# Splitting the norms and the first sort of a graph kernel in two, with a PSUM operand for the sorts' scans

## What was changed

The first sort makes its one-hots and running counts for each piece of columns by itself, and the second piece's count is joined to the first's through the shift. The large scans of the sorts take a zero in PSUM, broadcast, as second operand instead of the one-hots again. The column sums of the batch norm take in tiles that VectorE has added in pairs beforehand, 12 products instead of 25 for the mean and 21 instead of 25 for the squares. The second layer norm computes its statistics for tiles 0 to 14, starts the tile loop, and does the other ten in steps inside the loop. Wg is widened by eight columns, W_gat times att_src and att_dst, so that the loop's product gives all 24 columns of HT, and the four operations behind the loop fall away.

```diff
+HALF = 3 * PART
...
-            root(4, rstd[:, :], mv[:, :, 1])
+            root(4, rstd[:, 0:HALF], mv[:, 0:HALF, 1])
...
-            tiles_in_pairs(act, turned3)
+            for t in range(T):
+                turned3(t, t % 2)
+                if t == 9:
+                    root(5, rstd[:, HALF:T], mv[:, HALF:T, 1])
...
             pe.wait_ge(bn_go, 1)
-            for t in range(T):
-                last = mm(B[4][:, 0:D], ones[:, :], AG[:, t, :], start=(t == 0), stop=(t == T - 1))
+            for t in range(7):
+                mm(B[4][:, 0:D], ones[:, :], AG[:, t, :], start=(t == 0), stop=False)
+            pe.wait_ge(bn_go, 2)
+            for t in (0, 1, 2, 3, 8):
+                last = mm(B[4][:, 0:D], ones[:, :], SQ[:, t, :], start=False, stop=(t == 8))
             last.then_inc(bn_done, 1)
-            for t in range(T):
+            for t in range(HALF):
                 if t % PART == 0:
                     pe.wait_ge(act_bn, t // PART + 1)
-                n = P if t < T - 1 else LAST
-                last = mm(B[5][:, 0:D], ones[0:n, :], SQ[0:n, t, :], start=(t == 0), stop=(t == T - 1))
-            last.then_inc(bn_done, 1)
+                mm(B[5][:, 0:D], ones[:, :], SQ[:, t, :], start=(t == 0), stop=False)
+            pe.wait_ge(bn_go, 3 + PARTS_N)
+            for t in range(HALF, HALF + PART):
+                mm(B[5][:, 0:D], ones[:, :], SQ[:, t, :], start=False, stop=False)
+            mm(B[5][:, 0:D], ones[0:LAST, :], SQ[0:LAST, T - 1, :], start=False, stop=True).then_inc(bn_done, 1)
...
-                    last = mm(B[2 + b][:, 0:GH * NE], ring_t[b][:, k, :], Wg[:, k, :], start=(k == 0), stop=(k == KT - 1))
+                    last = mm(B[2 + b][:, 0:ROW2], ring_t[b][:, k, :], Wg[:, k, :], start=(k == 0), stop=(k == KT - 1))
...
+            zero = B[4][:, 511:512]
+            v(ve.memset(zero, 0.0))
...
-            for key in range(T):
-                v.go(ts(onehot[:, key * C1:(key + 1) * C1], K16[:, :], float(key), 0.0, ALU.is_equal, ALU.add, accum_out=count[:, key:key + 1]))
+            pieces = []
+            for first, last in STARTS:
+                w = last - first
+                is_key, upto_here = (r[:, T * first:T * last].rearrange("p (k c) -> p k c", c=w) for r in (onehot, counts))
+                pieces.append((first, last, is_key, upto_here, onehot[:, T * first:T * last], counts[:, T * first:T * last]))
+                for key in range(T):
+                    if first:
+                        v.go(ts(is_key[:, key, :], K16[:, first:last], float(key), 0.0, ALU.is_equal, ALU.add, accum_out=count[:, key:key + 1]))
+                    else:
+                        v.go(ts(is_key[:, key, :], K16[:, first:last], float(key), None, ALU.is_equal))
             v.join()
+
+            def cumulate(piece):
+                first, last, is_key, upto_here, flat, flat_upto = piece
+                v(scan(flat_upto, flat, zero.to_broadcast([P, T * (last - first)]), 0.0, ALU.add, ALU.max))
+
+            def before_key(piece):
+                first, last, is_key, upto_here, flat, flat_upto = piece
+                v.go(ve.memset(at_end[:, 0:1], 0.0))
+                v(cp(at_end[:, 1:T], upto_here[:, 0:T - 1, last - first - 1]))
+
+            cumulate(pieces[0])
+            before_key(pieces[0])
+            v(tt(shift, pieces[0][3][:, :, STARTS[0][1] - 1], at_end, ALU.subtract))
+            v(tt(count, count, shift, ALU.add))
             ve.sem_inc(cnt_ready, 1)
             v(stt(REC[:, 0:C1, 1], blk, -float(P), lo, ALU.mult, ALU.add))
-            v.go(scan(at_end, count, count, 0.0, ALU.add, ALU.max))
-            v(scan(counts[:, 0:T * C1], onehot[:, 0:T * C1], onehot[:, 0:T * C1], 0.0, ALU.add, ALU.max))
...
-            v(tt(shift, start, B[7][:, 0:T], ALU.add))
+            v(stt(shift, B[7][:, 0:T], -1.0, start, ALU.add, ALU.add))
             v(tt(shift, shift, at_end, ALU.subtract))
-            v(stt(shift, shift, -1.0, count, ALU.add, ALU.add))
             ve.wait_ge(recs_zeroed, 32)
-            for first, last in STARTS:
+            for piece in pieces:
+                first, last, is_key, upto_here, flat, flat_upto = piece
                 w = last - first
                 here = slice(first, last)
+                if first:
+                    v(tt(shift, shift, pieces[0][3][:, :, first - 1], ALU.add))
+                    cumulate(piece)
+                    before_key(piece)
+                    v(tt(shift, shift, at_end, ALU.subtract))
...
+            over_att = small[:, 0:KT * GH * NE].rearrange("p (k n) -> p k n", k=KT)
+            for i in range(2):
+                v(tt(over_att, Wg[:, :, 2 * GH:ROW2], attn_w[:, i, :].unsqueeze(1).to_broadcast([P, KT, GH * NE]), ALU.mult))
+                v(red(Wg[:, :, GH * i:GH * i + GH], over_att.rearrange("p k (h e) -> p k h e", e=NE), AX.X, ALU.add))
...
-                    v.go(scan(digits_upto[:, of], digit_is[:, of], digit_is[:, of], 0.0, ALU.add, ALU.max))
+                    v.go(scan(digits_upto[:, of], digit_is[:, of], zero.to_broadcast([P, some]), 0.0, ALU.add, ALU.max))
...
             ve.sem_inc(bn_go, 1)
+            v(tt(SQ[:, 0:9, :], AG[:, 7:16, :], AG[:, 16:25, :], ALU.add))
+            tt(SQ[:, 0:4, :], SQ[:, 0:4, :], SQ[:, 4:8, :], ALU.add).then_inc(bn_go, 1)
             ve.wait_ge(bn_done, 1)
...
+            ve.wait_ge(act_bn, PARTS_N)
+            upper = SQ[:, HALF:HALF + PART - 1, :]
+            tt(upper, upper, SQ[:, HALF + PART:T - 1, :], ALU.add).then_inc(bn_go, 1)
             ve.wait_ge(act_bn, PARTS_N + 1)
...
-            for n, ag, x1 in parts:
+            def add_part(n):
+                ag, x1 = parts[n][1:]
                 ve.wait_ge(act_bn, PARTS_N + 1 + n + 1)
-                v.go(tt(x1, x1, ag, ALU.add))
+                v(tt(x1, x1, ag, ALU.add))
+
+            def spread_of(t):
+                v.go(ve.bn_stats(st6[:, t, :], X[:, t, :]))
+
+            for n in range(HALF // PART):
+                add_part(n)
+                for t in range(PART * n, PART * n + PART):
+                    spread_of(t)
             v.join()
-
-
-            statistics(X, mv, 4)
-            reciprocal(4, rstd[:, :])
+            moments(mv, 4, 0, HALF)
+            reciprocal(4, rstd[:, 0:HALF])
+
+            def second_half():
+                for n in range(HALF // PART, PARTS_N):
+                    add_part(n)
+                    yield
+                    for t in range(PART * n, PART * n + PART):
+                        spread_of(t)
+                    yield
+                v.join()
+                moments(mv, 5, HALF, T)
+                yield
...
-                cp(HT[:, t, 2 * GH:ROW2], B[2 + b][:, 0:GH * NE]).then_inc(h_out, 1)
-            tiles_two_ahead(ve, center3, h_read)
+                cp(HT[:, t, :], B[2 + b][:, 0:ROW2]).then_inc(h_out, 1)
+            later = second_half()
+            center3(0, 0)
+            center3(1, 1)
+            for t in range(T):
+                if t < 8:
+                    next(later, None)
+                if t + 2 == HALF:
+                    reciprocal(5, rstd[:, HALF:T])
+                if t + 2 < T:
+                    center3(t + 2, t % 2)
+                h_read(t, t % 2)
...
-            for i in range(2):
-                v(tt(nodes2, HT[:, :, 2 * GH:ROW2], small_w(i), ALU.mult))
-                v(red(HT[:, :, GH * i:GH * i + GH], by_head(nodes2), AX.X, ALU.add))
             ve.sem_inc(tab2_ready, 1)
```

More of the change, by code:

```diff
@@ L263, in build @@
         Wc, bc = sb("Wc", [P, KT, QKVN]), sb("bc", [P, QKVN])
-        Wg = sb("Wg", [P, KT, GH * NE])
+        Wg = sb("Wg", [P, KT, ROW2])
         attn_w = sb("attn_w", [P, 5, GH * NE])
@@ L346, in build @@
                    (Wo[:, :, :], A["L0_mix_Wo"].rearrange("(k p) n -> p k n", p=P)),
-                   (Wg[:, :, :], A["L0_ffn_W_gat"].rearrange("(k p) n -> p k n", p=P))]
+                   (Wg[:, :, 2 * GH:ROW2], A["L0_ffn_W_gat"].rearrange("(k p) n -> p k n", p=P))]
         weights += [(rowv[:, i, :], A[n].partition_broadcast(P))
@@ L655, in _ @@
             for n, ag, sq in parts:
-                act.wait_ge(bn_go, 1 + n + 1)
+                act.wait_ge(bn_go, 2 + n + 1)
                 act.activation(sq, ag, ACT.Square).then_inc(act_bn, 1)
@@ L660, in _ @@
             for n, ag, sq in parts:
-                act.wait_ge(bn_go, 1 + PARTS_N + n + 1)
+                act.wait_ge(bn_go, 3 + PARTS_N + n + 1)
                 act.activation(ag, ag, ACT.Tanh).then_inc(act_bn, 1)
-            root(4, rstd[:, :], mv[:, :, 1])
+            root(4, rstd[:, 0:HALF], mv[:, 0:HALF, 1])
             def turned3(t, b):
@@ L722, in _ @@
                 act.activation(nexp, nexp, ACT.Exp).then_inc(node_done, 1)
-            root(5, gstat[:, :, 1], gstat[:, :, 1])
+            root(6, gstat[:, :, 1], gstat[:, :, 1])
             act.wait_ge(gate_go, 1)
@@ L1058, in _ @@
                     for q, key in enumerate(keys):
```

(14 more changed lines are left out.)

## The computation

```python
xn = _layernorm(x, axis=-1)
x = x + gnn(xn, src, dst, edge_weight, ...) + mix(xn[None], ...)[0]
x = x + ffn(_layernorm(x, axis=-1)[None], ..., edge_index)[0]
# gnn: support = x @ hamilton(weight); agg = segment_sum(edge_weight * support[dst], src)
#      mean, var over the nodes; tanh((agg - mean) * rsqrt(var + 1e-5) * gamma + beta)
# ffn: h = x @ W_gat; a_src = (h * att_src).sum(-1); a_dst = (h * att_dst).sum(-1)
#      leaky_relu(a_src[src] + a_dst[dst]), softmax over each node's edges, weighted sums of h
#      layer norm, mean over heads: scores; top 2 of 4 experts; out = sum of gate * mlp_e(x)
```

## Where the time went without the edit

| what | value |
|---|---|
| median of 3 runs | 1798.07 us (1796.13 to 1801.31) |
| the profiled execution | 1792.56 us, span 1790.8 us |
| GpSimd (POOL) | busy 1162.1 us (65%) |
| TensorE matmul (PE) | busy 1293.5 us (72%) |
| VectorE (DVE) | busy 1131.0 us (63%) |
| ScalarE (ACT) | busy 507.3 us (28%) |
| chain that ended last | POOL 44%, issue 17%, PE 17%, DVE 10%, DMA 8%, ACT 3% |
| its largest lines | POOL L518 22%, POOL L542 13%, PE L894 10%, DMA of L528 7% |

### Profiler output for the unedited kernel

The page is one execution under the profiler, slowest core; times in us unless marked ns, Lnnn a source line. Parts: engine busy times, 40 slices in busy tenths (PEclk is TensorE's granted clock), DMA queues, the critical chain, the costliest instruction groups (busy, mean ns, idle before and its releaser), DMA issues.

```text
span 1790.8 us, 19528 instructions
## 1 busy us (share of the span) xinstructions
PE 1293.5 (72%) x4711; PEld 790.1 (44%) x4711; DVE 1131.0 (63%) x3488; ACT 507.3 (28%) x985; POOL 1162.1 (65%) x1166
## 2 busy tenths in 40 slices
PE   0009882999993477777687777882799999998228
PEld 0007531555563234434344444662656666566113
DVE  7984538888993589999689899737500121122258
ACT  0005321222210333433334443313332332333111
POOL 2477777777777677777777777730077777777410
PEclk9999855999997579999679999666599999999655
DMA  5001200000000233333333333380012122222742
GB/s 150 6 2 43 88 2 2 2 2 3 3 2 2 79 100 98 103 100 98 89 101 100 104 101 103 94 143 2 0 35 57 45 70 46 59 59 66 222 108 72
DMA packets 103120, 114.55 MB, mean 64 GB/s; under 512 B 41814, under 2 KB 86388, under 8 KB 103028
## 3 DMA queue, kind: packets, MB, share of 16 engines
q0 software_dynamic: 43520, 62.08, 15.0%
q1 hardware_dynamic: 49436, 46.84, 8.1%
q10 hardware_dynamic: 10072, 4.58, 1.0%
HBM read 87.76 MB, written 25.65 MB: 63 GB/s over the span
## 4 chain that ended last, share of the span: by engine, by line
POOL 44%; issue 17%; PE 17%; DVE 10%; DMA 8%; ACT 3%; DVEq 1%; ACTq 0%; POOLq 0%; SPq 0%
POOL recs L518 22%; POOL RR L542 13%; PE bank L894 10%; DMA RT<-table,POSI 7%; POOL RT L528 6%; ACT RT L642 2%; PE bank L856 2%; DVE X L1658 2%; POOL firsts L534 1%; POOL RR L551 1%; DVE RR L1042 1%; PE bank L922 1%; PE bank L886 1%; PE bank L914 1%; PE bank L908 1%
## 5 line engine op out<-in xcount | busy, mean ns | idle before, releaser
L528 POOL DMA_INDIRECT RT<-table,POSI x440 | 457.5, 1040 | 140.7 <-PE bank L894 68.0
L518 POOL DMA_INDIRECT recs<-RS,POSI x392 | 397.5, 1014 | 178.3 <-issue 126.8
L894 PE MATMUL bank<-RT 128*128 128x256 f32 x880 | 345.9, 483 | 168.9 <-ACT RT L642 101.8
L642 ACT ACTIVATE RT<-RR,RS 128x128 f32<-128x128 f16 x440 | 229.9, 524 | 359.0 <-PE bank L894 357.2
L894 PEld LDWEIGHTS bank<-RT 128*128 128x128 f32 x880 | 158.8, 221 | 332.3 <-ACT RT L642 220.4
L542 POOL DMA_INDIRECT RR<-table,SRCSI x256 | 247.3, 966 | 81.2 <-issue 81.2
L1279 DVE TENSOR_SCALAR RR<-iota,K,VAL 128x256 f16<-128x256 f16 x516 | 186.9, 362 | 13.5 <-PE bank L856 12.0
L945 PE MATMUL bank<-XN,RQ 128*128 128x512 f32 (+1 forms) x448 | 181.5, 559 | 11.0 <-ACT RT L679 10.9
L1280 DVE TENSOR_SCALAR RR<-iota,K,KI 128x256 f16<-128x256 f16 x516 | 188.3, 365 | 0.0
L956 PE MATMUL bank<-RQ,RT 128*128 128x256 f32 x800 | 176.1, 379 | 0.0
L956 PEld LDWEIGHTS bank<-RQ,RT 128*128 128x128 f32 x800 | 151.8, 190 | 28.2 <-issue 8.6
(11 more groups left out here) (367 smaller groups left out, 1757.2 us busy)
## 6 DMA issues: line engine op xcount, KB each, us to landing
RT<-table,POSI POOLq DMA_INDIRECT x440, 2.8
recs<-RS,POSI POOLq DMA_INDIRECT x392, 2.1
y_dram<-ring_n SPq DMA_DIRECT2D x24, 256.0 KB, 2.2
y_dram<-ring_t SPq DMA_DIRECT2D x24, 256.0 KB, 2.2
RQ<-in_L_ffn_W SPq DMA_DIRECT2D x2, 2048.0 KB, 12.0
RR<-table,SRCSI POOLq DMA_INDIRECT x256, 2.4
RQ<-y_dram SPq DMA_DIRECT2D x8, 512.0 KB, 8.1
RR<-y_dram SPq DMA_DIRECT2D x8, 512.0 KB, 9.6
```

Source lines behind the costliest of these rows:

```text
L518: gp.indirect_dma_start(recs, at_index(POSI, c), REC[:, c, :], None).then_inc(scattered[h], 16)
L528: gp.indirect_dma_start(ROWS[j % 16], None, table1, at_index(POSI, j)).then_inc(slot[j % 16], 16)
L642: act.activation(SW[j % 8], of_chunk[j // BUNCH % 2][:, :, j % BUNCH], ACT.Copy, scale=REC[:, j:j + 1, 2]).then_inc(sw_ready, 1)
L894: mm(B[j // 2 % 4][:, 0:D], SW[j % 8], ROWS[j % 16], start=(j % 2 == 0), stop=(j % 2 == 1)).then_inc(seg_done, 1)
```

## Expected

Scatters, gathers and the norms between the graph layers were taken as the chain that ends last; -13.4 - 4.5 - 8 - 12.4 gave -38 us, taken as -36, so 1762 us, range 1746 to 1781.

## On the chip

Faster: a run takes 2.7% less time than it did.

The changed kernel took 1749.81 us (median; 1747.12 to 1754.78), the kernel before 1799.62 us beside it: a ratio of 0.9732, 95% interval 0.9714 to 0.975, so some 48 us less. The forecast was 1762 us. The two profiled executions lie closer together, 1790.8 and 1753.1 us of span: the one of before was quicker than its median, the one of after slower.

The account below looks back on a forecast made before the run.

Parts of the forecast that it names:

- its sum of 38.3: Whole kernel: first sort -13.4, first digit pass -4.5, gathers -8 and norms -12.4 us, written as -38 and taken as -36.
- The first sort, with only the first piece's scan ahead of the first scatter: Head of the scatters: 14.6 us of the 20.47 us scan leaves the chain, 1.2 us comes back, net -13.4 us.
- its condition that the scan left for later must not hold GpSimd: Under the scatters: a scan whose second operand lies in PSUM should not hold GpSimd, which keeps 0.96 us an instruction.
- The digit passes, whose scans would no longer hold GpSimd: Scatters and gathers: first digit pass about 4.5 us less; the two in the gathers lose some 11, 8 counted.
- that discount: Gathers: of some 11 us lost by two digit passes only 8 count, since TensorE and DMA also pace them.
- The column sums, fewer products on TensorE: Norms: mean from 25 to 12 products, 12.65 to about 6.4 us; squares from 25 to 21, 12.95 to 10.9 us.
- way to no gain: Scans still hold GpSimd, 14.6 us stalls scatters, deferred statistics stall the tile loop, TensorE's clock falls: near 1800 us.
- The second layer norm in two parts: Norms: three parts of five before centering saves 6 us; about 4.2 return as 1.5 us pieces delay the tile loop.
- Behind the loop: Norms, after the tile loop: four small operations go, 2.4 us less.
- The deduction of 2 us for the mixer's slack: Scatters: sum of -38 taken as -36, since the mixer's slack of some 30 us before the last scatter shrinks.

## Afterwards

### Why the prediction was right in its main mechanism and 12 us short

**Main cause.** The change took about 48 us (ratio 0.9732, 0.9714 to 0.975). GpSimd's indirect transfers stand one behind the other on the path that sets the end, and a VectorE scan with both operands in SBUF holds them for as long as it runs. With the operand in PSUM they run on at 0.96 us each, while the scan is no faster (20.54 us for 9,800 elements against 20.55). By the ratios, the PSUM operand alone gave about 18 us, the norms alone 15, the first sort in pieces alone 2, not clear of nothing. These sum to 35; the other 13 come only when the split and the PSUM operand are together. As a difference of four measured ratios the 13 is uncertain by several us; the trace of the split alone shows the same directly, one scatter that lasted 15.14 us, 14.2 longer than the others. The changed kernel with the same zero moved to SBUF took 1778.66 us, 28.9 more than with it in PSUM, and one scatter of it lasted 15.13 us under a scan of 14.74.

The Trainium skill says in "SBUF — State Buffer", section "SBUF: two separate sides", that VectorE and GpSimd share one pair of SBUF ports as an exclusive lock, and that a VectorE instruction with two SBUF inputs holds a GpSimd one that reads SBUF to its end. The traces agree: 15.13 us for a scatter that takes 0.96 alone. The Trainium skill says in "DVE: opcode table, instruction layouts, handler registers and perf-mode slots", section "6. Datapath and trigger behaviour", that the scan feeds its result back to an earlier stage and runs at half throughput. The traces agree here too: 2.1 ns an element from either memory, where an addition of 1,280 f32 elements took 1.49 us, 1.2 ns an element.

**Where the 12 us lie.** The forecast took 36 us off. Against it the stages gave 0.9 us more in the first sort, 4.3 in the scatters, 1.4 in the gathers and 2.6 in the norms, and the 2.3 us by which its sum of 38.3 had been lowered were not needed: 11.5 in all. The 2.6 in the norms hide two misses of opposite sign, the column sums (2 us too much) and the tile loop (4 us too little).

**The first sort, with only the first piece's scan ahead of the first scatter, forecast at 13.4 us less.** Measured 14.3: the first scatter moved from 62.4 to 48.0 us. The step held, and so did its condition that the scan left for later must not hold GpSimd. With the split alone it did: the scatters began 14.4 us earlier, and the one scatter held gave back 14.2.

**The digit passes, whose scans would no longer hold GpSimd, forecast at 4.5 us less in the scatters and 8 in the gathers.** The mechanism was right. Three scatters beside the first pass's scans had taken 8.9 us where three take 3.8 unhindered. From first to last the scatters took 8.8 us less on average. About 5 of these belong to that pass. Another 3.4 lie in one pause that the forecast did not have: ahead of the 114th scatter GpSimd stood idle for 5.18 and 5.31 us in the two traces with the old code, and for 1.67 to 2.04 in the three with the new. The pause now falls at some 194 us instead of 210; the profile names no releaser for it, and why it is shorter there is not shown. The rest is within what the scatters vary by: two executions with the same sort and the same scans differed by 7.3 us, as scatters met additions of two SBUF operands. The gathers took 9.4 us less, with 590.1 to 594.3 us in four traces against 599.4 to 603.6. Of the 11 us that the scans had cost GpSimd there the forecast counted 8, since TensorE and DMA also pace the gathers; that discount was too large by 1.4 us, less than the traces differ by among themselves.

**The column sums, fewer products on TensorE, forecast at 6.2 us less for the mean and 2 for the squares.** This step was wrong in its price, and for the squares in its result. Over three traces with the old code the mean took 12.64, 13.51 and 13.61 us, over five with the new 7.25 to 8.12: 5.6 less. The squares took 12.94, 11.25 and 11.25 us before and 11.15 to 11.21 after: 0.6 less on average, and nothing against two of the three. The price was an average over both levels of TensorE's clock, about half a us a product. TensorE enters the mean at its lower clock (1.2 GHz, granted 0.50) and is granted the full one (2.4 GHz, 1.00) 3 to 5.5 us later, with either code, so the products that fell away were those at the full clock:

```profile
1195.40:1200.00 4.60, 4.58 (x14) 3.80 (x15) 0.00 (x0) 0.00 (x0) 0.00 (x0) 0.65 0.74 198
1200.00:1204.00 4.00, 4.00 (x20) 3.52 (x19) 0.00 (x0) 0.00 (x0) 0.00 (x0) 1.00 1.03 387
```

These are two stretches of the mean before; the columns are the stretch, its length, busy us (and instructions) of PE, PEld, DVE, ACT and POOL, the granted clock, the DMA share and GB/s. A product is two instructions: about 0.65 us in the first, 0.40 in the second. After the change the seven products that start first took 5.83 us, at a granted clock of 0.56.

In the squares the clock took back what the four missing products gave. These are the squares with 25 products (with the PSUM operand alone) and with 21 (the changed kernel):

```profile
1200.00:1211.25 11.25, 11.25 (x50) 9.33 (x50) 4.25 (x4) 6.37 (x5) 0.00 (x0) 1.00 0.00 0
1181.88:1193.09 11.21, 11.21 (x42) 8.98 (x42) 5.47 (x5) 6.37 (x5) 0.00 (x0) 0.85 0.22 70
```

With the old code the granted clock stayed at 1.00 through the squares in two traces of three (0.87 in the kernel before); with the new it fell to the lower level for 3.4 us in all five, 0.85 over the whole stretch. Ahead of them TensorE had worked 12.6 to 13.6 us on the mean with the old code and 7.3 to 8.1 with the new, and then stood idle for 3.3 with either. That the shorter work on the mean brought the fall is not shown. A falling clock in the sums was among the conditions of the forecast's way to no gain; this one came true.

**The second layer norm in two parts, forecast at 6 us less, with 4.2 returned in the loop.** The 6 held: from the first addition to the first centred tile 18.1 us became 11.8. The 4.2 did not return, and this is the step of the prediction that failed most: the loop took 34.88 us, before 34.84. The stall itself was foreseen rightly, its first four tiles took 2.0 us each. But to place the statistics the loop had been written out, which the forecast gave no price, and that brought later tiles from 2.71 to 2.35 us a pair. That the two cancel is luck. With VectorE's part of eight tiles as a hardware loop again, their pairs took 2.5 to 2.75 us and the loop 36.12; with ScalarE's part as a loop it took 35.2. So VectorE's loop form had set the pace, by one execution of each. Behind the loop 2.4 us fell away, as forecast.

**The deduction of 2 us for the mixer's slack**, as the scatters would end nearer to the mixer block beside them, was not needed: the mixer's last addition came at 555.71 us, the last scatter at 567.95.

**The way to no gain** that the forecast named rested, for the most part, on scans that still hold GpSimd. That happened in the kernel with the zero in SBUF, and even it took about 18 us less than the kernel before (ratio 0.9899), where the norms alone gave 15.

**What stays open** is why the pause ahead of the 114th scatter became shorter, why TensorE's clock falls in the squares, and why the tile loop of before, unchanged, took 34.8 us in two kernels and 36.2 in a third. Not taken up by the change is the longest hold that is left: in the changed kernel a scatter at 216.62 us lasts 6.43 us under an addition of two SBUF operands of 6.82 us, as in the kernel before (6.42).

### What to carry to other kernels

Where GpSimd issues indirect transfers back to back, look beside each long VectorE instruction for one that is stretched: if it reads two SBUF tensors, give it an operand in PSUM, even a constant, and price it by the stretch and not by the instruction. A constant in SBUF does not do: one element a partition, broadcast, held a scatter for 15.13 us under a scan of 14.74, against 15.14 with the one-hots as second operand. Work moved from ahead of such a stage to underneath it is free only if it doesn't hold the stage: alone the split gained about 2 us and the operand 18, and the two with each other some 13 more. When products are taken away from TensorE, price them at the clock granted where they stood: 0.40 us each at the full one, where the average had been 0.5. When a hardware loop is written out to place something in it, price the loop's own form too.

### What the hardware showed that was not expected

- Four products fewer in the squares gave nothing against two traces of three: 25 products took 11.25 us at a granted clock of 1.00, 21 took 11.21 at 0.85.
- The chain before put some 0.33 us a pair of the tile loop down to ScalarE's sequencer. Taking ScalarE's loop away was not what helped: with it back the loop went from 34.88 to 35.2 us, while VectorE's loop over only eight tiles made it 36.12.
